# Feed-forward gate and up products of six of seven weight pieces by seven block products (Strassen) in place of eight, with the pieces written out

**Trace summary.** The page is one execution under the profiler, slowest core; times in us unless marked ns, Lnnn a source line. Parts: engine busy times, 40 slices in busy tenths (PEclk is TensorE's granted clock), DMA queues, the critical chain, the costliest instruction groups (busy, mean ns, idle before and its releaser), DMA issues.

```text
span 1030.9 us, 17052 instructions
## 1 busy us (share of the span) xinstructions
PE 990.6 (96%) x4850; PEld 789.3 (77%) x4850; DVE 635.0 (62%) x2155; ACT 485.3 (47%) x1531; POOL 349.0 (34%) x324
## 2 busy tenths in 40 slices
PE   7999999999799999999999999999988999999996
PEld 5776666666478888888888888888866788888884
DVE  4666767767635455554645555464588776777645
ACT  4447767776734454544545454454554222222313
POOL 1034455554504333242433324243155220222002
PEclk9999999999999999999999999999999999999998
DMA  6840000001214232332423233242132332223002
GB/s 222 254 137 19 21 23 22 21 12 33 71 37 128 72 119 82 89 114 72 127 71 117 81 96 109 70 128 61 40 131 77 123 122 81 81 81 122 0 0 82
DMA packets 78962, 86.29 MB, mean 84 GB/s; under 512 B 4800, under 2 KB 56128, under 8 KB 78912
## 3 DMA queue, kind: packets, MB, share of 16 engines
q1 hardware_dynamic: 78912, 85.70, 26.5%
HBM read 79.39 MB, written 6.29 MB: 83 GB/s over the span
## 4 chain that ended last, share of the span: by engine, by line
PE 83%; DVE 5%; issue 5%; ACT 2%; POOL 2%; DMA 2%; SPq 0%; POOLq 0%; ACTq 0%; DVEq 0%
PE bank L395 22%; PE bank L397 22%; PE bank L396 22%; PE bank L642 5%; PE bank L533 3%; PE bank L652 2%; PE bank L541 2%; POOL prob L1034 2%; PE bank L569 1%; PE bank L567 1%; PE bank L554 1%; DVE prob L1271 1%; DMA wqkv_r<-wqkv_dram 1%; DMA wv_r<-wv_dram 1%; DVE stats L1570 1%
## 5 line engine op out<-in xcount | busy, mean ns | idle before, releaser
L1034 POOL TENSOR_TENSOR prob<-prob,rinv 128x512 f32<-128x512 f32 x128 | 134.1, 1048 | 246.8 <-DVE rinv L1279 246.8
L855 ACT ACTIVATE prob<-prob,nmax 128x128 f32<-128x128 f32 x512 | 198.8, 396 | 1.7 <-DVE nmax L1271 1.7
L1271 DVE CUSTOM_DVE_ANT_0 prob<-bank,consts 128x128 f32<-128x128 f32 x512 | 117.6, 285 | 36.2 <-issue 36.2
L832 ACT ACTIVATE qc<-bank 128x512 f32<-128x512 f32 x64 | 38.3, 599 | 167.1 <-PE bank L397 167.1
L1400 DVE TENSOR_TENSOR pT_l<-bank,pT_h 128x512 fp32r<-128x512 f32 x64 | 44.1, 690 | 116.5 <-ACT pT_h L932 116.5
L395 PE MATMUL bank<-xnT_h,wq_h 128*128 128x512 f32 x256 | 105.8, 413 | 2.1 <-ACT xnT_h L817 1.5
L395 PE MATMUL bank<-wd_h,aT_h 128*128 128x512 f32 x256 | 106.1, 414 | 1.0 <-DVE aT_l L1405 0.5
L397 PE MATMUL bank<-xnT_h,wq_l 128*128 128x512 f32 x256 | 100.5, 393 | 0.0
L397 PE MATMUL bank<-wd_h,aT_l 128*128 128x512 f32 x256 | 100.5, 393 | 0.0
L396 PE MATMUL bank<-xnT_l,wq_h 128*128 128x512 f32 x256 | 100.5, 393 | 0.0
L396 PE MATMUL bank<-wd_l,aT_h 128*128 128x512 f32 x256 | 100.1, 391 | 0.0
(11 more groups left out here) (139 smaller groups left out, 2273.0 us busy)
## 6 DMA issues: line engine op xcount, KB each, us to landing
cw<-fw_dram SPq DMA_DIRECT2D x56, 192.0 KB, 2.7
cm<-fm_dram SPq DMA_DIRECT2D x56, 192.0 KB, 2.7
fw<-fw_dram SPq DMA_DIRECT2D x21, 512.0 KB, 3.5
fm<-fm_dram SPq DMA_DIRECT2D x21, 512.0 KB, 4.3
wq_r<-wq_dram SPq DMA_DIRECT2D x32, 256.0 KB, 2.9
wd_r<-wd_dram SPq DMA_DIRECT2D x32, 256.0 KB, 3.3
v_scratch<-v_st SPq DMA_DIRECT2D x16, 256.0 KB, 3.4
v_r<-v_scratch SPq DMA_DIRECT2D x16, 256.0 KB, 2.8
```

Source lines behind the costliest of these rows:

```text
L832: act.activation(qc[:, e, bass.ts(h, 512)], bank[i][:, :], ACT.Copy).then_inc(q_copied, 1)
L855: a = act.activation(prob[:, i, e, :], prob[:, i, e, :], ACT.Exp, bias=nmax[:, i, e:e + 1], scale=-1.0, accum_out=rsum[:, i, e:e + 1])
L1034: pool.tensor_tensor(prob[:, i], prob[:, i], bcast(rinv[:, i, :], P, True), ALU.mult)\
L1271: m = dve.tensor_tensor_reduce(prob[:, i, e, :], score_bank[:, bass.ts(e, P)], cmask, -scale, 3.4e38, ALU.add, ALU.min, nmax[:, i, e:e + 1])
```

**Timings so far.**

| what | value |
|---|---|
| time, median of 3 (lowest to highest) | 1032.39 us (1030.86 to 1033.88) |
| profiled execution, its own time | 1032.74 us |
| its span in the trace | 1030.9 us |
| TensorE matmul busy | 990.6 us (96%), 4850 instructions |
| VectorE busy | 635.0 us (62%) |
| ScalarE busy | 485.3 us (47%) |
| GpSimd busy | 349.0 us (34%) |
| share of TensorE in the chain that ended last | 83% |

**Reference program.**

```python
def _binary_diff_weight(w, base):
    d = w - base
    coeff = jnp.mean(jnp.abs(d))
    return base + coeff * jnp.sign(d)
W1 = _binary_diff_weight(w1, mean_w1)
W2 = _binary_diff_weight(w2, mean_w2)
W3 = _binary_diff_weight(w3, mean_w3)
gate = jnp.einsum('bsh,ih->bsi', hidden_states, W1)
up = jnp.einsum('bsh,ih->bsi', hidden_states, W3)
h = jax.nn.silu(gate) * up
return jnp.einsum('bsi,hi->bsh', h, W2)
```

**Change tried.** From the second piece on, the tokens' transposed activations are a 2 x 2 block matrix (halves of the model width by halves of the tokens) and the piece's weights are another (halves of the piece by halves of the model width). Gate and up are made from seven block products with sums of blocks (Winograd's form of Strassen's scheme). ScalarE copies partial sums out of the banks, VectorE adds them to others, GpSimd makes four sums of weight blocks a piece, and four combinations of token blocks are made once. GpSimd takes all remainders of the gate and up weights, and those of the transposed tokens, which VectorE took; ScalarE rounds the weights, which VectorE did from the second piece on, and copies each block of transposed tokens once more as float32. The loops over the pieces are written out.

```diff
 TensorE
-            def ffn_piece(p, first):
-                gate_up(p, 0, 0)
...
-            ffn_piece(0, True)
-            with pe.Fori(1, NP) as p:
-                ffn_piece(p, False)
-            ffn_out(NP - 1, 1)
+            def product(p, i, m, to, first, last):
...
+                pe.wait_ge(w13_l_ready, nth_split(p, i))
+                for k in range(2):
+                    begin, end = first and k == 0, last and k == 1
+                    wh, wl = w13_h[:, i, m, k, :], w13_l[:, i, m, k, :]
+                    pe.matmul(to[:, :], wh, xh[:, k, :], start=begin, stop=False, skip_group_check=True)
+                    pe.matmul(to[:, :], wh, xl[:, k, :], start=False, stop=False, skip_group_check=True)
+                    mm = pe.matmul(to[:, :], wl, xh[:, k, :], start=False, stop=end, skip_group_check=True)
+                mm.then_inc(part_ready, 1)
+            def direct(p, i, m):
+                if i == P1:
+                    pe.wait_ge(silu_done, 3 if p == 1 else 4 * p - 2)
+                    pe.wait_ge(hf_done, 3 if p == 1 else 4 * p - 2)
+                else:
+                    pe.wait_ge(part_copied, 6 * (p - 1) + {P6: 1, P7: 3, P4: 5}[i] + m)
+                product(p, i, m, bank[2 * m], i == P1, True)
+            def added(p, i, m):
...
+                    pe.wait_ge(done, 3 * (p - 1) + {P2: 0, P5: 1, P3: 2}[i])
+                product(p, i, m, bank[2 * m + 1], i != P3, True)
...
+            for p in range(1, NP):
+                direct(p, P1, 0)
+                direct(p, P1, 1)
+                ffn_out(p - 1, 1, 0)
+                added(p, P2, 0)
+                added(p, P2, 1)
+                ffn_out(p - 1, 1, 1)
+                direct(p, P6, 0)
+                direct(p, P6, 1)
+                ffn_out(p - 1, 1, 2)
+                direct(p, P7, 0)
+                direct(p, P7, 1)
+                ffn_out(p - 1, 1, 3)
+                direct(p, P4, 0)
+                direct(p, P4, 1)
+                added(p, P5, 0)
+                added(p, P5, 1)
+                added(p, P3, 0)
+                added(p, P3, 1)
+                for t in range(4):
+                    ffn_out(p, 0, t)
 ScalarE
+                rows_round(b, X2_BANK[b], x2T_turned, x2f[:, b // 4, :, bass.ts(b % 4, P)], x2f_ready)
+            def w2_round(p):
...
+            def keep_part(p, i, m, dst):
+                act.wait_ge(part_ready, products(p, i, m))
...
+                act.activation(dst[:, m, :], bank[2 * m][:, :], ACT.Copy).then_inc(part_copied, 1)
 GpSimd
+            def w13_rest(p, i):
+                pool.wait_ge(w13_h_ready, nth_split(p, i))
+                pool.tensor_tensor(w13_l[:, i], split_source(p, i), w13_h[:, i].bitcast(F32), ALU.subtract)\
+                    .then_inc(w13_l_ready, 1)
+            def weight_sums(p):
+                pool.wait_ge(wf_ready, 3 * p + 2)
...
+                pool.tensor_tensor(ws[:, S1], w_block(0, 1), w_block(1, 1), ALU.add).then_inc(ws_ready, 1)
+                pool.tensor_tensor(ws[:, S3], w_block(0, 0), w_block(0, 1), ALU.subtract).then_inc(ws_ready, 1)
+                pool.tensor_tensor(ws[:, S2], ws[:, S1], w_block(0, 0), ALU.subtract).then_inc(ws_ready, 1)
+                pool.tensor_tensor(ws[:, S4], w_block(1, 0), ws[:, S2], ALU.subtract).then_inc(ws_ready, 1)
+            def x2_rest(b):
...
+                pool.tensor_tensor(x2T_l[:, :, tok], x2f[:, b // 4, :, bass.ts(b % 4, P)],
+                                   x2T_h[:, :, tok].bitcast(F32), ALU.subtract).then_inc(x2T_l_ready, 1)
...
                     if last and b >= 6:
-                        w13_rest(b - 6)
+                        for i in (2 * (b - 6), 2 * (b - 6) + 1):
+                            w13_rest(0, i)
+                        for i in (2 * (b - 6), 2 * (b - 6) + 1):
+                            x2_rest(i)
 VectorE
-            def w13_split(p, c):
...
-            def w2_split(p, first):
...
-                dve.tensor_copy(h, wf[:, 2, :]).then_inc(w2_h_ready, 1)
+            def w2_rest(p):
+                dve.wait_ge(w2_h_ready, p + 1)
                 h, l = (w[:, :, :].rearrange("p c n -> p (c n)") for w in (w2_h, w2_l))
                 dve.tensor_tensor(l, wf[:, 2, :], h.bitcast(F32), ALU.subtract).then_inc(w2_l_ready, 1)
+            def add_gate(p, u, n, i, kept):
+                dve.wait_ge(part_ready, products(p, i, 0))
...
+                dve.tensor_tensor(silu[:, u % 2, :], bank[1][:, :], kept[:, 0, :], ALU.add).then_inc(gate_sum, 1)
+            def add_up(p, u, n, i, kept):
...
+                dve.tensor_tensor(hf[:, u % 2, :], bank[3][:, :], kept[:, 1, :], ALU.add).then_inc(up_sum, 1)
+            def combine(i):
...
```

More of the change, by code:

```diff
@@ L257, in decoder_layer, with w_block, split_source, splits @@
         BLOCK_BANK = (0, 1, 0, 6)
+        P1, P2, P6, P7, P4, P5, P3 = range(7)
+        S1, S2, S3, S4 = range(4)
+        UNITS = ((0, 0), (0, 1), (1, 1), (1, 0))
+        def w_block(k, c):
+            return wf[:, 0:2, :].rearrange("p m (k i) -> p m k i", k=KT)[:, :, 2 * k:2 * k + 2, bass.ts(c, P)]
+        def split_source(p, i):
+            if p == 0:
+                return w_block(i % 2, i // 2)
+            return (w_block(0, 0), w_block(1, 0), ws[:, S2], ws[:, S3], w_block(1, 1), ws[:, S1], ws[:, S4])[i]
+        def splits(p):
+            return 4 + 7 * (p - 1) if p else 0
+        def products(p, i, m):
+            return 14 * (p - 1) + 2 * i + m + 1
+        def x_block(k, h):
+            return x2f[:, h, 2 * k:2 * k + 2, :]
+        def token_block(h, l, k):
+            return ((x2T_h if l == 0 else x2T_l)[:, 2 * k:2 * k + 2, bass.ts(h, DM)])
+        T1, T2, T4, T3 = range(4)
+        def combined(l, i):
+            if i == T3:
+                return token_block(1, l, 0)
+            return (xc_h, xc_l)[l][:, i]
+        def combined_f32(i):
+            return (x_block(0, 0), x_block(1, 1), x_block(1, 0), x_block(0, 1))[i]
+        def nth_split(p, i):
+            return splits(p) + ((P1, P2, P4, P5, P3, P6, P7).index(i) if p == 1 else i) + 1
         block = ctx.enter_context(nc.Block())
@@ L733, in _, with gate_up @@
             turn_rows(5, X2_BANK[5], NB + 6, x2T_turned)
-            def gate_up(p, h, c):
+            def gate_up(h, c):
                 u = 2 * h + c
[L737 to L741, removed]
+                pe.wait_ge(w13_l_ready, 2 * c + 2)
+                if u >= 2:
+                    pe.wait_ge(silu_done, u - 1)
+                    pe.wait_ge(hf_done, u - 1)
@@ L750, in ffn_out @@
+            def ffn_out(p, h, t):
                 pe.wait_ge(hT_l_ready, 4 * p + 2 * h + 2)
                 pe.wait_ge(w2_l_ready, p + 1)
[L752 to L759, removed]
@@ L761, in ffn_piece @@
-            def ffn_piece(p, first):
-                gate_up(p, 0, 0)
[L763 to L775, removed]
+                if counted(8 * p + 4 * h + t - 3):
+                    pe.wait_ge(ffn_added, 8 * p + 4 * h + t - 3)
@@ L777, in _ @@
+                for c in range(2):
+                    tok = bass.ts(t, P)
+                    mm = split_product(bank[4 + t][:, :], hT_h[:, h, c, tok], hT_l[:, h, c, tok],
+                                       w2_h[:, c, :], w2_l[:, c, :], c == 0, c == 1)
+                mm.then_inc(ffn_ready, 1)
             pe.wait_ge(x2T_h_ready, 4)
             pe.wait_ge(x2T_l_ready, 4)
-            ffn_piece(0, True)
-            with pe.Fori(1, NP) as p:
-                ffn_piece(p, False)
-            ffn_out(NP - 1, 1)
+            gate_up(0, 0)
@@ new lines, in _ @@
+            pe.wait_ge(cross_added, 64)
+            turn_rows(6, X2_BANK[6], NB + 7, x2T_turned)
+            turn_rows(7, X2_BANK[7], NB + 8, x2T_turned)
+            gate_up(0, 1)
+            pe.wait_ge(x2T_h_ready, 8)
+            pe.wait_ge(x2T_l_ready, 8)
+            gate_up(1, 0)
+            gate_up(1, 1)
+            for t in range(4):
+                ffn_out(0, 0, t)
+            for p in range(1, NP):
[17 more added lines that the diff above has]
+                added(p, P3, 1)
+                for t in range(4):
+                    ffn_out(p, 0, t)
@@ L786, in _ @@
+            for t in range(4):
+                ffn_out(NP - 1, 1, t)
         @block.scalar
@@ L964, in cross_iteration, with w13_round @@
                         x2_round(2 * (b - 6) + 1)
[L966 to L972, removed]
+            def w13_round(p, i):
+                if p == 0 or i in (P1, P2, P4):
+                    act.wait_ge(wf_ready, 3 * p + 2)
+                else:
+                    act.wait_ge(ws_ready, 4 * (p - 1) + {P5: 1, P7: 2, P6: 3, P3: 4}[i])
+                if p == 1:
+                    if i < 4:
+                        act.wait_ge(gu_ready, 3 + i // 2)
+                elif p > 1:
+                    act.wait_ge(part_ready, products(p - 1, i, 1))
+                act.activation(w13_h[:, i], split_source(p, i), ACT.Copy).then_inc(w13_h_ready, 1)
             def sign(p, m):
```

(218 more changed lines are left out.)

116 lines of the change are left out of this document (74 added, 42 removed).

**Forecast.** The prediction took TensorE as the limit from the second piece on: 1032.4 - 16.5 (fewer matmuls) - 1.4 (no loop starts) + 1.5 (entry to the feed-forward) = 1016.0 us, range 1011 to 1027.

**Outcome.** Change in run time: +1.2%.

The kernel after the change takes 1043.99 us (median of four runs, 1042.84 to 1048.05) against 1032.57 us for the kernel before beside it: a ratio of 1.0119 over all runs of both (the two medians alone give 1.0111), with a 95% interval of 1.0088 to 1.015. It is slower, by about 11.4 us. The forecast was 1016 us, with a range of 1011 to 1027.

A forecast was written before the change was run, and what follows sets the result against it.

The forecast's parts named there:

- Fewer matmuls: Feed-forward pieces on TensorE: 84 gate and up matmuls in place of 96, saving 2.74 us a piece, 16.5 us for six.
- no loop start: Feed-forward pieces written out: the short stall at each loop start, an estimated 0.3 us, goes, some 1.4 us in all.
- The work added must fit under a piece: Feed-forward: added work hides under a piece of about 30 us, with GpSimd at 21.6 us and ScalarE about 17 us.
- the tightest step: Sum after the fifth block product: 1.4 us to free its bank; an add of about 0.7 us fits if VectorE is free.
- The entry to the feed-forward: Start of the feed-forward, not covered by TensorE: token remainders on GpSimd and copies on ScalarE lose 1.5 us.
- The rival named: Six pieces each wait over 3.5 us at the banks or for GpSimd's weights: about 1037 us; chance of slower 0.07.

**Why the prediction was wrong.**

The measured time is 1044 us where 1016 was forecast, and the main cause is GpSimd: it is late with its results, and it holds VectorE's operations meanwhile. With its sums, remainders and differences from the second piece on cut to an eighth of their columns, no instruction moved and two copies on ScalarE added to fill the tiles, the kernel took 1017.5 us, ratio 0.9844 to the kernel before. The order of the queues decides how much of this reaches TensorE: with signs, rebuilds and output adds between the first and second feed-forward pieces put in another order and the computation whole, the kernel took 1044.5 us, as slow as the change, and with the rebuild of each next piece's down weights moved to the end of the piece as well, 1031.9 us.

**Fewer matmuls: right.** The forecast was that a steady piece is TensorE alone, at 32.94 us, and that twelve matmuls fewer and no loop start save 2.74 us each and 1.4 us in all. The sixth piece, which overlaps no further difference on GpSimd, takes 30.0 us in the kernel after, and pieces three to six take 29.9 to 30.0 us where all of GpSimd's work was cut. Of the 17.9 us forecast, the traces show 17.4 to be had: 14.7 in five pieces and 2.7 in the last.

**The work added must fit under a piece: this step failed.** The forecast summed GpSimd's fourteen operations to 21.6 us, under a piece of 30 us, and took that as hidden. The busy time was near that: 24.31 us in the third piece. The excess is what GpSimd's operations lost by waiting for VectorE's. Two things were left out.

First, GpSimd and VectorE hold each other. A VectorE operation with two inputs in SBUF, the on-chip memory of the tiles, waits until GpSimd's instruction is through, and the other way round: the rebuild took 1.93 us on average in place of 1.28, the product of two SBUF tiles 1.71 in place of 0.74, while sums that read a bank stayed at 0.68. The rebuild of the next piece's down weights stands in VectorE's queue ahead of the sum that frees a bank (where TensorE adds up its products). In pieces three to five it took 3.23 to 3.24 us, 1.95 more than alone, and TensorE waited 1.7 to 2.0 us for that sum; in the second piece it waited 2.5 us there. The forecast had called this the tightest step and had 0.7 us for the sum if VectorE is free; the sum did take 0.67 us, and VectorE was not free. With that rebuild moved to the end of the piece the kernel took 1040.2 us, ratio 1.0074: a wait of 1.3 to 1.6 us came back at the next sum, behind a remainder of hidden values that took 2.77 us beside GpSimd's difference. An unhindered piece takes 29.95 us; pieces three to five of the kernel after lose 8.1 us over that (2.0, 2.3 and 3.8), in these waits and in matmuls at a lower clock behind some of them.

Second, the hand-over from the first piece to the second was not in the sum at all, and it cost most. There GpSimd has no earlier piece to work ahead in: weight sums, the difference for the down weights, seven remainders and three differences for the third piece follow without a pause from 808 to 842 us. Behind this stand two groups of waits. TensorE waits 6.0 us for the first piece's output add, which VectorE reaches only after the rebuild of the second piece's down weights and a remainder of a token combination, both late and held (2.31 and 2.29 us in place of 1.28 and 1.23). Later it waits 2.2 us for a copy on ScalarE that stands behind the signs for the third piece, which wait for GpSimd's differences, and 1.1 us for a copy behind hidden values that VectorE's rebuilds for the third piece made late. The second piece takes 47.5 us, 17.5 us over the 29.95 of an unhindered one: TensorE waits 12.4 us within it, and some 17 matmuls after waits go at half the pace, 3.4 us more, with a granted clock of 0.83 in 825 to 855 us. The rest is the slower start after each wait. With only the differences left whole and the rest of GpSimd's work cut, the piece still took 40.7 us; with the differences cut as well, 32.1.

**The entry to the feed-forward: about right in size.** 1.5 us of loss were set there, for token remainders on GpSimd and copies on ScalarE. In the profiled runs the first gate product started at 788.50 us in place of 785.07, but attention was already 1.5 us later before it (773.23 against 771.69 for the same matmul), which leaves 1.9 us. The chain of waits there now runs through three of the new token copies on ScalarE, 0.5 us each, and not through GpSimd's remainders.

**The sum, from the two traces.** The start of the second piece is 3.0 us later; five pieces of 29.95 in place of 32.9 us give 14.7 back and the last piece 2.7; 17.5 and 8.1 are lost in the pieces. That is 11.2 us, and the spans differ by 11.3.

**The rival named was near in kind.** It had waits at the banks or for GpSimd's weights, over 3.5 us in each of six pieces, and 1037 us. The loss was in four pieces, and two thirds of it in one. A chance of 0.07 for it was too low: the forecast rested on a busy sum of 21.6 us that fits under the piece, and not on when each operation has to be done and who holds whom meanwhile.

What stays open: how much of the 26.5 us between 1044.0 and 1017.5 is GpSimd's own time and how much the holding. The cut takes both away at once, and only in pieces three to five can part of the holding be read by itself, as the rebuild's 1.95 us. With both changes of order and the work whole the kernel took 1031.9 us, ratio 0.9985, so order recovers 12 us of it, no more than to the time before the change; an order that recovers the rest was not tried.

**What to carry to other kernels.**

Moving work to an idle engine is not free because its busy sum fits under the stage: write down by when each result is due, above all at the first pass, where no earlier pass lets the engine run ahead. Ahead of the operation that frees a bank, put nothing in that queue that waits for the loaded engine or that it can hold; moving one such operation was not enough here, as another took its place. To see what the load is worth, cut its columns and leave every instruction and wait in place; to see what the order is worth, change it with the work whole. Here the cut gave back 26.5 us, one change of order nothing, and two together 12 us: load and order each have a part.

**What the runs showed of the hardware.**

GpSimd and VectorE take turns by whole instructions where VectorE's operation has two SBUF inputs: 3.23 us for a rebuild of 1.28, and 2.77 us for a remainder of 0.69, each ending about its own duration after the end of GpSimd's instruction. Operations with one input in a bank took 0.68 us at the same time.

The granted clock fell for a short time behind some of TensorE's waits: after the 6.04 us wait in the second piece the matmuls went at the lower of the two levels, while after one of 2.47 us at 859.43 they kept their pace. Some of TensorE's matmuls in the kernel after:

```profile
830.09 0.77 PE L456 MATMUL bank<-w_h,hT_h 128*128 128x512 f32 x1 [6.04 <-DVE xs L1772]
...
831.50 0.63 PE L456 MATMUL bank<-w_h,hT_h 128*128 128x512 f32 x1
...
832.78 0.63 PE L823 MATMUL bank<-x2T_h,w_h 128*128 128x512 f32 x1
...
834.88 0.39 PE L823 MATMUL bank<-x2T_h,w_h 128*128 128x512 f32 x1
```

From 831.50 to 832.78 three matmuls take 1.28 us, 0.43 us each, where the steady pieces have 0.227; so 1.2 GHz in place of 2.4. A wait can thus cost more than its own length: the 17 slow matmuls of the second piece add 3.4 us to its 12.4 us of waits.
